# Graph 0's neighbour lists made a tile sooner and in pieces, and a new order around the first additive attention, on one core of a Trainium2 chip

**Trace summary.** The page is one execution under the profiler, slowest core; times in us unless marked ns, Lnnn a source line. Parts: engine busy times, 40 slices in busy tenths (PEclk is TensorE's granted clock), DMA queues, the critical chain, the costliest instruction groups (busy, mean ns, idle before and its releaser), DMA issues.

```text
span 2615.0 us, 44116 instructions
## 1 busy us (share of the span) xinstructions
PE 2241.3 (86%) x13502; PEld 1097.9 (42%) x13502; DVE 2001.4 (77%) x6179; ACT 1252.9 (48%) x1587; POOL 1512.6 (58%) x1534
## 2 busy tenths in 40 slices
PE   4683658998989898998989898989999998989898
PEld 2342435335633355325633464335533563336422
DVE  6557647888798889887898889888888768745663
ACT  5411313466336733575336733674347623572254
POOL 4447777757767576757677576757675776100000
PEclk9885788999999999999999999999999999998999
DMA  6457348844675457645684558544783358210100
GB/s 130 80 83 83 82 59 107 89 113 78 75 107 89 94 71 111 95 112 72 72 111 93 105 66 108 86 111 72 103 92 90 64 50 107 15 55 3 34 17 9
DMA packets 119831, 208.85 MB, mean 80 GB/s; under 512 B 40594, under 2 KB 66324, under 8 KB 119588
## 3 DMA queue, kind: packets, MB, share of 16 engines
q0 software_dynamic: 48800, 100.04, 38.2%
q1 hardware_dynamic: 60036, 70.77, 8.9%
q10 hardware_dynamic: 10752, 35.13, 4.3%
HBM read 171.84 MB, written 8.39 MB: 69 GB/s over the span
## 4 chain that ended last, share of the span: by engine, by line
PE 55%; DVE 20%; issue 11%; ACT 9%; POOL 2%; DMA 2%; ACTq 1%; DVEq 0%; SPq 0%; POOLq 0%
PE ps L1909 8%; PE ps L1780 8%; PE ps L1896 7%; PE ps L1872 7%; PE ps L1898 7%; PE ps L1614 4%; DVE U L912 3%; ACT U L1333 3%; PE ps L1818 3%; PE ps L1820 2%; POOL rows L496 2%; DVE rows L709 2%; ACT U L1319 1%; DVE rows L712 1%; PE ps L1542 1%
## 5 line engine op out<-in xcount | busy, mean ns | idle before, releaser
L496 POOL DMA_INDIRECT rows<-hscr,idx x1525 | 1511.3, 991 | 718.8 <-issue 524.2
L1333 ACT ACTIVATE U<-ps 128x1024 f32<-128x1024 f32 x512 | 521.5, 1023 | 339.4 <-PE ps L1898 329.1
L920 DVE CUSTOM_DVE_ANT_0 junk<-ps,mb 128x512 bf16<-128x512 f32 x768 | 510.9, 691 | 128.1 <-PE ps L1872 119.4
L1896 PE MATMUL ps<-U 99*128 99x512 bf16 x1024 | 390.1, 381 | 10.4 <-ACT U L1319 7.0
L1898 PE MATMUL ps<-mT,identbig 128*128 128x512 fp8e4 x1024 | 388.8, 380 | 0.0
L1872 PE MATMUL ps<-U 96*128 96x512 bf16 x768 | 292.8, 381 | 21.5 <-DVE mxp L920 9.7
L1909 PE MATMUL ps<-U,vaug 128*17 128x512 f32 x2048 | 270.0, 598 | 38.9 <-ACT U L1333 38.2
L1703 PE MATMUL ps<-identb,onesb 128*128 128x512 bf16 (+1 forms) x1224 | 277.0, 364 | 1.8 <-ACT U L1267 1.8
L1780 PEld LDWEIGHTS ps<-haug,U 128*128 128x128 f32 x2048 | 272.8, 207 | 3.5
L1780 PE MATMUL ps<-haug,U 128*128 128x131 f32 x2048 | 274.1, 293 | 0.0
L833 DVE SCALAR_TENSOR_TENSOR U<-U,dcs,ps 128x1024 f32<-128x1024 f32 x128 | 163.3, 1277 | 112.1 <-PE ps L1820 83.8
(11 more groups left out here) (226 smaller groups left out, 3029.3 us busy)
## 6 DMA issues: line engine op xcount, KB each, us to landing
adjk<-in_adj SPq DMA_DIRECT2D x64, 512.0 KB
adjm<-in_adj ACTq DMA_DIRECT2D x64, 512.0 KB
rows<-hscr,idx POOLq DMA_INDIRECT x1525
U<-parts SPq DMA_DIRECT2D x720, 32.0 KB
x<-in_x SPq DMA_DIRECT2D x8, 512.0 KB, 4.4
hscr<-hA SPq DMA_DIRECT2D x8, 512.0 KB, 4.4
out_x<-U SPq DMA_DIRECT2D x8, 512.0 KB
U<-parts ACTq DMA_DIRECT2D x48, 32.0 KB
```

What stands on the lines that cost most here:

```text
L496: pool.indirect_dma_start(out=rows[:, t % 2, k * C:(k + 1) * C], out_offset=None, in_=hscr[par][:, :], in_offset=bass.IndirectOffsetOnAxis ...
L920: V.tensor_tensor_reduce(out=junk[:, n * HALF:(n + 1) * HALF], in0=ps[:, MXB + n, :], in1=mb[:, t, n * HALF:(n + 1) * HALF], scale=1.0, sc ...
L1333: A.activation(PT3[:, n % 2, 2 * m:2 * m + 2, :], ps[:, 2 * m:2 * m + 2, :], ACT.Exp).then_inc(p_ready.sem, 1)
L1896: M(o, stackk[0:KS, h, k * P:(k + 1) * P], stackq[0:KS, h, ih * HALF:(ih + 1) * HALF], start=True, stop=False)
```

**Timings so far.**

| | before |
|---|---|
| median of 3 runs | 2613.83 us (2611.7 to 2616.61) |
| profiled execution: its time, its span | 2616.93 us, 2615.0 us |
| TensorE busy | 2241.3 us (86%) |
| VectorE busy | 2001.4 us (77%) |
| GpSimd busy | 1512.6 us (58%) |
| ScalarE busy | 1252.9 us (48%) |
| chain that ended last | PE 55%, DVE 20%, issue 11%, ACT 9%, POOL 2%, DMA 2% |

**Task.**

```python
# layer 0: up to S=25 neighbours of lowest index, gathered rows, maximum, linear, relu
scores = where(adj != 0, -arange(N), -inf); vals, idx = top_k(scores, 25)
feats = where(valid, h[idx], -inf); agg = feats.max(axis=2)     # relu'd where degree <= 25
x += relu(concat([h, agg]) @ W0 + b0)
# layers 1 and 2: additive attention over all 1024 nodes (relu / leaky relu 0.2; elu behind layer 1)
e = act(Wh @ a_src + (Wh @ a_dst).T); att = softmax(where(adj > 0, e, NEG)); x += [elu](att @ Wh)
# layer 3: attention with 8 heads of 16, masked by adj, q/k/v/o projections; an empty row gives nan
x += (softmax(where(adj == 0, -inf, q @ k.T / 4)) @ v) @ Wo.T + bo
```

**Modification.** In `first`, pair 1 of graph 0 is made ahead of the loop over the picked tiles, and turn sl of the loop makes pair sl+2 of graph 0 (in the last turn pair 0 of graph 1), in two pieces: keys and the first rounds behind the first chunk's maximum, the rest behind the second's. The gathered rows' maxima (`reduce_rows`) move from the end of a turn to ahead of its third chunk. ScalarE's copies of adjacency bits and their transposes, and TensorE's, follow a tile sooner, interleaved with diagonals and spreads; the first spreads alternate between two PSUM banks. In the stages, layer 1's attention loses six filler matmuls; the transposes of the next graph's features come ahead of the first logits; the output projection of the graph before is cut in halves, the second behind mask transpose 4; its residual sums stand around `add_row`, not beside the first tile; and the row of empty nodes is made beside the first scores of layer 3 in another bank, not at the end of its last group. One of the stacks of k for head 0 is loaded from SyncE's queue and not ScalarE's. The arithmetic is the same.

```diff
+def spread_bank(sl, v):
...
+    return ABANK if sl == 0 and v % 2 else OUTB
...
-y3_full = count("y3_full", 1)
+y3_full = count("y3_full", 2)
...
             for n, (side, part) in enumerate(PART_ORDER):
-                if h == 0 and side == 1:
+                if h == 0 and side == 1 and part > 0:
...
             elif n == 0 and not_first(g):
-                dve.wait_ge(y3_full.sem, y3_full.before(g, 1))
+                dve.wait_ge(y3_full.sem, y3_full.before(g, 2))
...
-    def last_residual(done):
+    def last_residual(half, done):
         dve.wait_ge(y3_full.sem, done)
-        for t in range(T):
+        for t in range(4 * half, 4 * half + 4):
...
                                           scalar=nancol[:, t:t + 1], in1=xB[:, t, :], op0=ALU.add, op1=ALU.add)
-        last.then_inc(xo_ready.sem, 1)
+        if half == 1:
+            last.then_inc(xo_ready.sem, 1)
...
     def stages(g, par, a, n):
...
         def beside_first(jt):
             if jt == 0:
-                if not_first(g):
-                    last_residual(y3_full.before(g, 1))
...
                     beside(lists, 3, 1 - par, ROUNDS + 2, ROUNDS + 4)
+            elif jt == 3:
                 beside(finish_rows, 0, 1 - par)
-            elif jt == 3:
...
         add_max(g, 0)
+        if not_first(g):
+            last_residual(0, y3_full.before(g, 1))
         add_row(g, 0)
+        if not_first(g):
+            last_residual(1, y3_full.before(g, 2))
...
         qkv(g)
+        beside(mark_empties, 1 - par)
...
         ahead(lists, 1, par, 4)
-        beside(mark_empties, 1 - par)
...
         if a is None:
-            last_residual(y3_full.of(g, 1))
+            last_residual(0, y3_full.of(g, 1))
+            last_residual(1, y3_full.of(g, 2))
...
     def first(a, n):
...
             if c == 0:
+                if sl >= 1:
+                    dve.wait_ge(acc_done, sl)
...
         compare(1)
+        pair(a, 1, 0)
...
             q = CHUNKS * sl
-            pair(a, sl + 1, 0)
+            g, n_pair, par = (a, sl + 2, 0) if sl < 2 else (n, 0, 1)
+            if sl >= 1:
+                finish_rows(a, PICKED + sl - 1, 0, 2 * sl - 2)
...
             compare(q + 2)
-            if sl >= 1:
-                finish_rows(a, PICKED + sl - 1, 0, 2 * sl - 2)
+            make_key(g, 2 * n_pair, MXB)
+            make_key(g, 2 * n_pair + 1, MXB + 1)
+            lists(g, n_pair, par, 0, ROUNDS)
...
             compare(q + 3)
+            lists(g, n_pair, par, ROUNDS)
+            if sl >= 1:
+                finish_rows(a, sl - 1, 0, 2 * sl - 1)
+            reduce_rows(a, PICKED + sl)
+            take_max(q + 2)
+            compare(q + 4)
...
                 norm_rows_A(n, 1)
-            else:
-                finish_rows(a, sl - 1, 0, 2 * sl - 1)
-            take_max(q + 2)
-            compare(q + 4)
...
             compare(q + 5)
-            reduce_rows(a, PICKED + sl)
...
         finish_rows(a, PICKED - 1, 0, 2 * PICKED - 1)
-        pair(n, 0, 1)
         pair(n, 1, 1)
+        pair(n, 2, 1)
...
         finish_rows(a, 2 * PICKED, 0)
-        pair(n, 2, 1)
...
-    def empties_row(g):
+    def empties_row(g, bank):
...
         act.wait_ge(erow_full.sem, erow_full.of(g, 1))
-        A.activation(erow[:, :], bankb(ABANK)[0:1, :], ACT.Copy)
-        A.activation(erowb[:, :], bankb(ABANK)[0:1, :], ACT.Copy).then_inc(erow_ready.sem, 1)
+        A.activation(erow[:, :], bankb(bank)[0:1, :], ACT.Copy)
+        A.activation(erowb[:, :], bankb(bank)[0:1, :], ACT.Copy).then_inc(erow_ready.sem, 1)
...
         apart(act)
-        for part in range(3):
-            if part < 2:
-                act.wait_ge(qk_act.sem, qk_act.of(g, (5, 8)[part]))
+        for part in range(1, 3):
+            if part == 1:
+                act.wait_ge(qk_act.sem, qk_act.of(g, 8))
...
         def bits_first(jt):
             if jt == 1:
+                beside(evac_agg, 0)
                 take_x(g)
-                if is_first(g):
-                    beside(evac_agg, 0)
...
         beside(evac_hA)
-        if not_first(g):
-            beside(evac_agg, 0)
...
         beside(evac_agg, 4)
+        beside(empties_row, MXB + 1)
...
                 ahead(adj_T, 7, ABANK)
-            if half == 14:
-                beside(empties_row)
...
-        def spread_out(sl):
-            for v in range(QUADS):
+        def spread_out(sl, v0=0, v1=QUADS):
+            for v in range(v0, v1):
...
                     act.wait_ge(hot_made, T * ((sl - 1) * CHUNKS + v // 2 + 1))
-                A.activation(spread[:, 4 * v * P:4 * v * P + w], ps[:, OUTB, 0:w], ACT.Copy).then_inc(spread_made, 1)
+                A.activation(spread[:, 4 * v * P:4 * v * P + w], ps[:, spread_bank(sl, v), 0:w], ACT.Copy).then_inc(spread_made, 1)
...
         A.activation(hp[:, 0, :].rearrange("p (t c) -> p t c", t=T), hA[:, :, :], ACT.Copy).then_inc(hp_act, 1)
+        adj_bits(a, 2)
...
         spread_out(0)
-        tile(a, 2)
+        adj_T(a, 2, MXB)
...
         evac_hA(a)
+        tile(a, 4)
+        tile(a, 5)
         for sl in range(PICKED):
-            g, t = (a, 2 * sl + 4) if sl < PICKED - 1 else (n, 0)
-            tile(g, t)
-            if sl < PICKED - 1:
+            g, t = (a, 6) if sl == 0 else (n, 2 * sl - 2)
+            last = sl == PICKED - 1
+            adj_bits(g, t)
+            if not last:
                 diagonals(sl + 1)
-            tile(g, t + 1)
-            if sl < PICKED - 1:
-                spread_out(sl + 1)
+            adj_T(g, t, MXB)
+            adj_bits(g, t + 1)
+            if not last:
+                spread_out(sl + 1, 0, 2)
+            adj_T(g, t + 1, MXB + 1)
+            if not last:
+                spread_out(sl + 1, 2)
+            evac_first(PICKED + sl, 2 * sl)
...
             masks(3 * sl, min(3 * sl + 3, T))
-            evac_first(PICKED + sl, 2 * sl)
-        tile(n, 2)
-        tile(n, 3)
         tile(n, 4)
+        tile(n, 5)
         evac_first(2 * PICKED, 2 * PICKED)
-        tile(n, 5)
...
         evac_first(T - 1, T - 1)
-        empties_row(a)
+        empties_row(a, ABANK)
...
         pe.wait_ge(diag_made, sl * QUADS + v + 1)
-        if sl + v > 0:
+        if sl > 0:
             pe.wait_ge(spread_made, sl * QUADS + v)
-        M(ps[:, OUTB, 0:w], onesh, diag[:, 4 * v * P:4 * v * P + w], start=True, stop=True).then_inc(spread_full, 1)
+        elif v >= 2:
+            pe.wait_ge(spread_made, v - 1)
+        M(ps[:, spread_bank(sl, v), 0:w], onesh, diag[:, 4 * v * P:4 * v * P + w], start=True, stop=True).then_inc(spread_full, 1)
...
-    def trans_hA(g):
-        pe.wait_ge(hA_ready.sem, hA_ready.of(g, 1))
-        for n in range(2):
-            if n == 0:
-                if not_first(g):
-                    pe.wait_ge(mT_made.sem, mT_made.before(g, T - 1))
-            else:
-                pe.wait_ge(abank_act.sem, abank_act.of(g, 1 + (PICKED if is_first(g) else 0)))
-            for t in range(4 * n, 4 * n + 4):
-                last = pe.transpose(ps[:, ABANK, (t % 4) * P:(t % 4 + 1) * P], hA[:, t, :], ident[:, :])
-            last.then_inc(hTA_full.sem, 1)
+    def trans_hA(g, n):
+        if n == 0:
+            pe.wait_ge(hA_ready.sem, hA_ready.of(g, 1))
+            if not_first(g):
+                pe.wait_ge(mT_made.sem, mT_made.before(g, T - 1))
+        else:
+            pe.wait_ge(abank_act.sem, abank_act.of(g, 1 + (PICKED if is_first(g) else 0)))
+        for t in range(4 * n, 4 * n + 4):
+            last = pe.transpose(ps[:, ABANK, (t % 4) * P:(t % 4 + 1) * P], hA[:, t, :], ident[:, :])
+        last.then_inc(hTA_full.sem, 1)
...
-    def erow_T(g, lists_of):
...
-        if lists_of is not None:
-            pe.wait_ge(key_made.sem, key_made.of(lists_of, T))
+    def erow_T(g, bank):
...
         pe.wait_ge(ch_mb.sem, ch_mb.of(g, 1))
-        pe.wait_ge(abank_dve.sem, abank_dve.of(g, T))
         for t in range(T):
-            last = pe.transpose(bankb(ABANK)[0:1, t * P:(t + 1) * P], ecol[:, t:t + 1], identb[:, :])
+            last = pe.transpose(bankb(bank)[0:1, t * P:(t + 1) * P], ecol[:, t:t + 1], identb[:, :])
...
         apart(pe)
+        masks(0)
         if l == 0:
-            keep_going(zbank(0, 0), 3)
-        masks(0)
-        if l == 1:
+            beside_tile(-2)
+        else:
...
         c_rows(g, l)
-        keep_going(MXB + 1, 3)
+        if l == 0:
+            beside_tile(-1)
+        else:
+            keep_going(MXB + 1, 3)
...
             elif l == 0 and jt == 1:
-                beside_tile(-1)
...
-    def next_scores(g, grp, v):
+    def next_scores(g, grp, v, beside_of):
...
             pe.wait_ge(mx_used.sem, mx_used.of(g, u - 1))
+        if u == MX0 + 1 and beside_of is not None:
+            pe.wait_ge(erow_ready.sem, erow_ready.of(beside_of, 1))
...
-    def out_project(g):
-        pe.wait_ge(attT_ready.sem, attT_ready.of(g, 1))
-        for t in range(T):
-            o = ps[:, t // 4, (t % 4) * P:(t % 4 + 1) * P]
+    def out_project(g, half):
```

(81 more changed lines are left out.)

**Estimate beforehand.** The prediction took the picked tiles to set the opening's pace up to 204 us, and a chain of waits to bound the stages. Opening 25 plus stages 21 make 46 us off 2614, or 2568 us, range 2540 to 2598.

**After the run.** Change in run time: -2.6%.

The changed kernel takes 2544.97 us, median of 4 runs (2537.41 to 2549.75), beside 2612.86 us for the kernel before (2611.7 to 2616.61): ratio 0.9737, 95% interval 0.9722 to 0.9753. It is 67.9 us faster. The profiled execution took 2549.75 us with a span of 2547.9 us.

What follows compares the result with a forecast made beforehand.

Steps and rivals of the forecast that it cites:

- both places: Where the prediction saw the time: the opening, near 25 us, and the stages, 21 us over seven graphs.
- how far graph 1's first gather moves: Opening: VectorE's maxima free the buffer for GpSimd's gather at 240.1 us; that moment's move, near 25 us, is the gain.
- two dead stretches of TensorE: Opening, 93 to 107 and 152 to 166 us: TensorE waits behind the gathered rows' maxima; about 11 us back at each.
- earlier transposes: Opening, on ScalarE: shorten the first two turns over the picked tiles towards the third's 38 us, 4 us each.
- VectorE's load: Opening: a pair of lists in every turn, about 11 us each, gives some 5 us of the gain back.
- GpSimd's idle time: Opening: 25.6 us idle for a list; claimed not to count, only the start of graph 1's gathers.
- The stages: The layers' work after the opening: 3 us a graph over seven graphs, 21 us.
- feature transposes at the start of layer 1: Stages: these transposes and their copies stand in the chain of waits, near 3 us.
- copies of the empty row: Stages, end of layer 3: two copies of 1.00 us each stand in the chain of waits.
- half of the residual sums: Stages: the added residual half takes about 1 us from the gain.
- The other side: Slower case, chance 0.05: VectorE's pieces delay compares some 15 us a turn, residual sums and evacuations enter the chain; about 2622 us.

**Why the prediction came out right, and its opening too small.**

The forecast was 2568 us with a range of 2540 to 2598; the measured 2545 us lies in the range, 23 us under the likeliest case. The direction and both places were right.

**The main cause.** In the opening the time follows the moment at which GpSimd starts graph 1's gathers, and that moment moved from 242.6 to 198.2 us, 44.4 us sooner. From it on GpSimd issues without a pause, and in graph 0's first attention VectorE waits for the rows of graph 1 (31.9 us before and 41.9 us after, between 200 and 420 us); in all eight traces, with starts from 195 to 243 us, the last of these waits ends 135.2 to 136.6 us behind that moment. Two rows of work lead to it, and both had to move. GpSimd issues 125 indirect gathers for graph 0 and then, without a pause, those of graph 1. Before, it stood still for 25.6 and 27.0 us, both times for a list that VectorE had not made. The change makes the lists a tile sooner and frees the row buffers sooner, and both waits go. The 125 issues by themselves, with those waits left out, take 172.7 us and not 164.5, so 52.6 - 8.2 = 44.4 us are left. The other row is VectorE's: graph 1's first gather also needs the maxima of graph 0's fourth gathered tile, which end 2.8 us ahead of it in both kernels, at 239.8 and at 195.4 us. The opening alone put into the kernel before gains 45.0 us, the stages' new order alone 23.5 us.

**The step that was mis-sized: how far graph 1's first gather moves.** The prediction said that VectorE's maxima release that gather, that the chain of waits then follows the gathers until about 378 us, and that the opening is worth what that moment moves. This holds: the last wait ended at 378.5 us before. But it put the move at 25 us (22 for two dead stretches of TensorE, 8 for earlier transposes, less 5 for VectorE's load), where it measured 44.4, and it held GpSimd's idle time to be worth nothing. Two things were wrong. VectorE's row moved by 44.4 us and not 25: the picks (TensorE's fetching of three tiles by one-hot matrices) ended 37.6 us sooner, and the stretch from their end to the end of the fourth tile's maxima shrank from 35.0 to 28.2 us, in part since the maxima of the third gathered tile (4.1 us, at 205.0 us before) no longer stand in it. And GpSimd's row would have held the gather back had its waits for lists stayed. With the maxima alone moved in the kernel before, VectorE's row came 19.8 us sooner, GpSimd still waited 38 us for lists, graph 1's first gather moved by 12.3 us and the time by 7.2 us (1.3 to 8.6). With GpSimd alone made to idle 25 us at its third tile in the changed kernel, that gather came 20.2 us later and the kernel took 2561 us, 16 us more than the change, although the picks ended at 169 us as against 167. What the kernel before would gain from GpSimd's waits alone, with VectorE's order left, was not run; with its maxima ending at 239.8 us it could be some 3 us at most in that gather (an estimate from the 2.8 us above).

**TensorE's dead stretches.** They were real and did go: where the loop over the picked tiles took 42, 14, 45, 14 and 38 us (turns and dead stretches), it now takes 40, 42 and 38 us. So the dead stretches gave their whole 28 us and not 22; the earlier transposes, counted at 8 us, can be at most the 5 us by which the first two turns shrank; and the first pick starts 5.6 us sooner (at 45.2 and not 50.8 us), which wasn't counted. But they are half of the story. With the maxima alone moved in the kernel before, the picks ended only 12.8 us sooner. With lists early but the maxima at the turn's end, GpSimd waited 38 us for buffers, graph 1's first gather started at 228.8 us and the kernel took 2574 us. A gather needs a list and a free buffer; the move of one alone turns one wait into the other.

**VectorE's load.** The 5 us set against the gain for a pair of lists in every turn don't show: VectorE is busy for 32 to 34 us of each turn, but no turn got longer.

**The stages: the sum was right, by luck in part, since its parts were not.** 21 us were counted, 3 us a graph (the items named, 2 and 3 us less 1, give 4). The stages alone gained 23.5 us. The feature transposes at the start of layer 1, sized at 3 us a graph, are nearly all of it: with them (and the first aggregate and the six fillers) put back the kernel took 2565 us, 20 us more. The copies of the empty row, sized at 2 us a graph from two rows of 1.00 us in the chain of waits, were worth about 0.5 us in graph 5 (the last step of layer 3 went from 3.62 to 3.14 us): ScalarE idled 1.2 us in the steps beside it, and the chain names the copies in whose place that idle time would stand. The half of the residual sums that now stands ahead of the first logits costs about what was said, 1.2 us together with the rest of what moved there.

**The other side.** The prediction feared that the lists in pieces hold up the compares by 15 us a turn and put the time at about 2622 us (not a sum of terms that it gives). It did not come about: before, VectorE waited 13.5 and 14 us in each of the first two turns for one pick, and the halves of the lists fill that time.

**Why the gathers themselves got slower.** A tile's 25 gathers take 33.9 us in the new opening where they took 30.6 us (third gathered tile, first to last issue). The rows show where: single issues are longer when they run beside VectorE's compares (they make the one-hot matrices) or its maxima of gathered rows. In the changed kernel one issue lasts as long as eight compares:

```profile
96.67 3.24 DVE L1088 TENSOR_SCALAR U<-U,outT 128x1024 bf16<-128x1024 f16 x8
96.71 3.33 POOL L500 DMA_INDIRECT rows<-hscr,idx  x1 [0.30 <-issue]
```

Of graph 0's 125 issues, 20 before and 29 after run beside such work for 0.3 us or more; together they take 8.1 and 15.4 us over 0.94 us each. All others take 0.95 and 0.96 us on average, and 0.97 us in the busiest turn, so the higher DMA share (0.73 and 0.84 in the second and third turn, 0.53 and 0.40 in those before) is not what lengthens them. So 7.3 of the 8.2 us lie in those issues. Before, GpSimd's waits fell into the time of many of the compares. A run with the compares moved away was not made.

**What to carry to other kernels.**

Before an engine's idle time is called free, follow that engine forward to where the others wait for it: if it runs there without a gap, the idle time ahead is on the path, however early, as far as what else is needed at that place also comes sooner. A place where two rows of work meet within a few microseconds moves only when both move. Where the idle time beside a releaser's name is no longer than that of its neighbours, the engine lost nothing there: count the instructions to know which one needs it, and set its end beside that one's start. A step in the chain of waits is worth its duration less the idle time that its engine has in the same step without it.

**What the runs showed of the hardware.**

- An indirect gather costs GpSimd 0.94 us and 0.30 us between two, 1.25 us each, when VectorE's compares or maxima of gathered rows don't run beside it. Beside them single issues took up to 4.4 us; over the opening the mean was 164.5 / 125 = 1.32 us before and 172.7 / 125 = 1.38 us after.
- GpSimd takes up a wait ahead of its turn: in the kernel before, the record of the wait for the fifth gathered tile's buffer starts at 193.25 us, 12 issues ahead of the gather (209.86 us) that it guards. So a releaser's name can stand at an earlier instruction than the one that needs it.
- The rows land well behind the issue. With GpSimd delayed, the last issue of graph 0's last tile ended at 218.1 us and VectorE, which waited for the data, started at 225.6 us, 7.5 us later. The Trainium skill, Perfetto Trace Analysis, section DMA Instruction — SWDGE (GPSIMD), says that the profiler ends such an instruction when the last descriptor is generated and not when the data has moved; the trace agrees, by these 7.5 us.
- The granted clock of TensorE in the stretches in which it waited for VectorE was 0.71 and 0.68 of full speed, that is, in part at the lower of its two levels (1.2 and 2.4 GHz), and 0.92 to 1.00 in the turns that run through.
